# A deeper expert pipe in a fused layer of linear recurrence and routed experts, with the row scatters spaced differently

## Chip, cores and metric

One core of one Trainium2 chip runs the whole layer in one launch, in fp32. The metric is the device time of that launch in microseconds. Lines L1 to L1669 are those of the kernel before.

## What is computed

The input x has 32 sequences of 256 tokens of 128 values, 8192 tokens in all. The reference, cut to what matters:

```python
xn = layernorm(x)
# recurrent branch, per sequence
x_proj, z = split(xn @ W_in.T)                      # 2 x 256 channels
x_conv = silu(causal depthwise conv of 4 taps(x_proj))
x_ssm = x_conv @ W_x.T                              # 16 B, 16 C, 256 dt
dt = softplus(dt_in @ W_dt.T + b_dt); alpha = clip(sigmoid(dt * 0.1), 0.01, 0.99)
h_t = alpha_t * h_(t-1) + (1 - alpha_t) * sigmoid(mean(B)) * x_conv_t
mix = ((h * sigmoid(mean(C)) + D * x_conv) * silu(z)) @ W_out.T
# routed branch, 8 experts, the best 2 of each token
y_e = (silu(xn @ w1[e]) * (xn @ w3[e])) @ w2[e]
out = x + mix + sum over the two chosen e of softmax(logits)[e] * y_e
```

## The kernel before, in words

**Recurrent branch.** The tokens go through in 16 groups of 512. A step of the mixer (`mixer` calls `mix` on each engine) convolves the next group, projects this one, and does the recurrence of the one before; `chain` on VectorE is the recurrence in pieces 0 to 4 (L1278 to L1317), and counts its pieces in s_ch, seven per group. Groups up to 11 are done before the experts; group 11 is held: its gates are copied to held_g (L1073), and its chain pieces 1 to 4 are done by VectorE between the first expert tiles. The rest of the groups come after the experts. `add_out(g)` (L1345 to L1353) adds the result of group g-2 to xacc.

**Routing.** VectorE chooses the two experts of each token and writes tables of slots (`place`, then L1422 to L1458; each `link` adds one to s_dve, 78 before the tables). GpSimd then scatters every token's row to the slots of its two experts in DRAM: 128 indirect transfers in L564 to L568, each held back by `follow(i)` until other engines have come to a given point.

**Expert tiles.** The 16384 pairs of token and expert make 36 tiles of 512 slots (31 whole ones, 4 that two experts share, and a half one). For a tile t the stages are:
- SP loads w1 and w3 of the expert (L391), its rows (L398) and w2 (L426), into two buffers each
- TensorE transposes the rows into the first half of PD (`transp`, L806); ScalarE rounds weights (`round_w`, L1089) and rows (`round_x`, L1112) to a high part, and VectorE takes the low parts (`low_w`, L1485, and `low`, L1472)
- TensorE does `up`: twice six matmuls of 512 columns, into PA (s_h1) and PB (s_h3)
- ScalarE takes silu of PA (`gate`, L1118), VectorE multiplies it with PB into hid (`glu`, L1479)
- TensorE does `down` (L863) into the second half of PD, and VectorE scales it by the router's share into the ring yo of eight tiles (`scale_y`, L1540)
- GpSimd scatters the four blocks of 128 rows of yo to moe_out in DRAM (L571 to L582): 142 indirect transfers in all. The first waits for the scale (s_yc), the other three for `up` and `transp` of later tiles. `match`, `share` and `sum_p` on VectorE prepare the shares and the destinations.

TensorE's order is up(t), transp(t+1), down(t-1); VectorE's is `tile_step_v`, L1543 to L1558:

```python
low_w(t + 1); glu(t); match(t + 1); low(t + 1); share(t + 1); scale_y(t - 1); sum_p(t + 1)
```

**Joining the two.** After the last scatter GpSimd issues 16 accumulating transfers of 512 KB (L587 to L596), one for each of the two expert shares of eight blocks of 1024 tokens. Blocks 6 and 7 are first and go into xacc; VectorE's add of group 14 (block 6) waits for both shares of its block:

```python
if static and (g - 2) // 2 in EARLY:
    ve.wait_ge(s_got[(g - 2) // 2], 16 * TOP_K)
```

The other blocks are accumulated behind that, and SP stores the last blocks at the end.

## Time and profile before

| | |
|---|---|
| median of 3 runs | 484.99 us (484.72 to 485.34) |
| the profiled execution | 485.01 us |
| its span, first to last instruction | 483.2 us |
| granted TensorE clock, mean | 0.962 |
| TensorE matmul / weight load busy | 429.9 us (89%) / 308.6 us (64%) |
| VectorE busy | 394.6 us (82%) |
| ScalarE busy | 290.8 us (60%) |
| GpSimd busy | 313.3 us (65%) |

The busy shares are means over stages: up to 36 us the rows are loaded and normalised, to 222 us the mixer runs beside the row scatters, from 222 to 409 us the expert tiles run, and after them the rest of the mixer and the accumulating transfers. A row that names an engine and a line gives its start, its duration and, in square brackets, how long the engine was idle before it and what released it. Durations of neighbouring rows overlap by about 0.1 us, so the cost of a piece in a full queue is the distance from its start to the next start.

### The profile page before, as it was taken

To read this page: it belongs to the slowest core of one execution; us is meant where nothing else is said; L and a number is where in the kernel's file an instruction comes from. 1 tells how busy PE (TensorE), PEld (TensorE's weight loads), DVE (VectorE), ACT (ScalarE), POOL (GpSimd) and SP (SyncE) were. 2 spreads that over 40 slices of the span, in tenths; PEclk is the share of its full clock that TensorE was granted. 3 is DMA by queue.
4 is the path that set the end of the run, shared out by engine and by line. 5 is a ranking of instruction groups with operands and counts; after the bars stand their busy time and mean duration, and the time that the engine had idled before them with its cause. 6 is when DMAs were issued, how large, how long until landed. Compare 5 with 4: busy or idle time off the path is not lost. (4 is left out here: it accounts for less than half of the span.)

```text
span 483.2 us, 8662 instructions
## 1 busy us (share of the span) xinstructions
PE 429.9 (89%) x2412; PEld 308.6 (64%) x2412; DVE 394.6 (82%) x836; ACT 290.8 (60%) x406; POOL 313.3 (65%) x346
## 2 busy tenths in 40 slices
PE   0989969999999999995999999999999999997633
PEld 0887424555554455544889888898988998553432
DVE  5999985999999999984987767676776875987994
ACT  2773566788888988886444443444434454688530
POOL 4647777777777775740277777777777777746210
PEclk9999989999999999997999999999999999999785
DMA  9951144131121312142567765665555551039996
GB/s 248 297 146 46 51 146 143 47 94 52 51 94 51 94 45 83 46 149 69 154 200 229 227 202 180 185 191 175 176 183 164 183 157 58 12 58 189 197 211 173
DMA packets 48076, 65.91 MB, mean 136 GB/s; under 512 B 8424, under 2 KB 30223, under 8 KB 48048
## 3 DMA queue, kind: packets, MB, share of 16 engines
q1 hardware_dynamic: 35952, 38.51, 27.9%
q0 software_dynamic: 10944, 25.52, 19.6%
q10 hardware_dynamic: 1152, 1.57, 1.1%
q8 instruction: 10, 0.16, 0.1%
q14 instruction: 18, 0.15, 0.1%
HBM read 42.09 MB, written 32.78 MB: 155 GB/s over the span
## 5 line engine op out<-in xcount | busy, mean ns | idle before, releaser
L581 POOL DMA_INDIRECT moe_out<-xnT,dst_u x142 | 146.6, 1033 | 67.5 <-issue 31.7
L567 POOL DMA_INDIRECT moe_in<-xn,slot_u x128 | 133.7, 1044 | 46.0 <-issue 34.8
L1118 ACT ACTIVATE xn<-PA 128x1024 f32<-128x1024 f32 (+1 forms) x36 | 36.5, 1015 | 62.6 <-PE PA L829 55.5
L1479 DVE TENSOR_TENSOR xn<-xn,PB 128x1024 f32<-128x1024 f32 (+1 forms) x36 | 43.4, 1205 | 34.3 <-PE PB L829 30.7
L863 PE MATMUL PD<-xnT,xn 128*128 128x128 f32 x536 | 65.7, 275 | 0.0
L863 PEld LDWEIGHTS PD<-xnT,xn 128*128 128x128 f32 x536 | 62.8, 192 | 0.5 <-issue 0.5
L720 PE MATMUL PA<-xnT,Wtap 128*128 (+4 forms) x128 | 59.4, 608 | 0.0
L707 PE MATMUL PC<-xc,Wc 128*128 128x512 f32 x128 | 58.1, 597 | 0.0
L720 PEld LDWEIGHTS PA<-xnT,Wtap 128*128 128x128 f32 x128 | 25.2, 197 | 32.4 <-issue 32.4
L707 PEld LDWEIGHTS PC<-xc,Wc 128*128 128x128 f32 x128 | 23.6, 194 | 23.7 <-issue 23.7
L1296 DVE TENSOR_TENSOR_SCAN hbuf<-al,gbuf 128x512 f32<-128x512 f32 x32 | 37.4, 1211 | 0.1
L1342 DVE SCALAR_TENSOR_TENSOR acc<-PA,cw,acc 128x510 f32<-128x510 f32 (+2 forms) x48 | 35.4, 738 | 2.5 <-ACT acc L1022 2.3
L1112 ACT ACTIVATE xhi<-PD 128x512 fp32r<-128x512 f32 (+1 forms) x36 | 21.2, 590 | 25.1 <-PE PD L806 25.1
L694 PE MATMUL PB<-WoT,y 128*128 128x128 f32 x240 | 31.0, 283 | 3.8 <-DVE y L1313 3.5
L694 PEld LDWEIGHTS PB<-WoT,y 128*128 128x128 f32 x240 | 28.5, 195 | 7.3 <-DVE y L1313 6.8
L1034 ACT ACTIVATE th<-ebuf,bdt 128x512 f32<-128x512 f32 x32 | 21.3, 713 | 17.3 <-DVE ebuf L1323 17.3
L726 PE MATMUL PB<-xnT,WinT 128*128 (+1 forms) x64 | 30.2, 595 | 1.1 <-ACT bdt L941 1.0
L1540 DVE TENSOR_TENSOR xnT<-PD,slot_p 128x512 f32<-128x512 f32 (+1 forms) x36 | 24.6, 682 | 8.0 <-PE PD L863 7.6
L825 PE MATMUL PA<-xhi,whi 128*128 128x512 f32 x62 | 27.7, 446 | 1.5 <-issue 0.7
L1055 ACT ACTIVATE ebuf<-PC,bdt 128x512 f32<-128x512 f32 x32 | 20.2, 683 | 14.3 <-PE PC L707 14.3
L1089 ACT ACTIVATE whi<-xnT 128x512 fp32r<-128x512 f32 x36 | 22.6, 627 | 8.6 <-issue 4.8
L681 PE MATMUL PD<-ident,tg 128*128 128x128 f32 x128 | 18.5, 293 | 10.0 <-ACT tg L1077 10.0
(214 smaller groups left out, 917.6 us busy)
## 6 DMA issues: line engine op xcount, KB each, us to landing
xnT<-moe_w SPq DMA_DIRECT2D x36, 256.0 KB
xn<-moe_in SPq DMA_DIRECT2D x31, 266.0 KB
out_dram<-moe_out POOLq DMA_DIRECT2D x10, 512.0 KB, 15.4
xnT<-moe_w SPq DMA_DIRECT2D x36, 128.0 KB, 2.1
out_dram<-xacc SPq DMA_DIRECT2D x7, 512.0 KB, 3.5
xacc<-moe_out POOLq DMA_DIRECT2D x6, 512.0 KB, 6.6
moe_out<-xnT,dst_u POOLq DMA_INDIRECT x142
moe_in<-zrow SPq DMA_DIRECT2D x8, 266.0 KB, 3.2
```

What stands on the lines that cost most here:

```text
L567: gp.indirect_dma_start(xs_dram, bass.IndirectOffsetOnAxis(ap=slot_u[:, k, j:j + 1], axis=0), xn_row[:, j, :], None).then_inc(s_scat, 16)
L581: gp.indirect_dma_start(yt_dram, bass.IndirectOffsetOnAxis(ap=dst_u[:, t, j:j + 1], axis=0), yo[t % OUTS][:, j, :], None, bounds_check=PAI ...
L694: last = pe.matmul(PB[:, j * D:(j + 1) * D], y2[:, k, j * P:(j + 1) * P], WoT[:, k, :], start=(k == 0), stop=(k == 1))
L707: last = pe.matmul(PC[:, c_ * GROUP:(c_ + 1) * GROUP], Wc[:, k, c_ * P:(c_ + 1) * P], xc[:, slot, k, :], start=(k == 0), stop=(k == 1))
L720: last = pe.matmul(both[:, :, j:SEQ], Wtap[:, TAPS - 1 - j, :], src[:, :, 0:SEQ - j], start=(j == 0), stop=(j == TAPS - 1))
L726: last = pe.matmul(PB[:, c_ * GROUP:(c_ + 1) * GROUP], WinT[:, INNER + c_ * P:INNER + (c_ + 1) * P], source(g), start=True, stop=True)
L825: pe.matmul(o, whi[:, b, at], xhi[:, b, :], start=True, stop=False)
L863: last = pe.matmul(PD[:, 512 + j * D:512 + (j + 1) * D], hid[b][:, k * SLOTS + j * P:k * SLOTS + (j + 1) * P], (w2x[t - FULL] if mixed and ...
L1118: act.activation(halves(sil, t), halves(PA[:, :], t), ACT.Silu).then_inc(s_sil, 1)
L1296: last = ve.tensor_tensor_scan(hbuf[:, c_, :], al[:, c_, :], gbuf[:, c_, :], 0.0, ALU.mult, ALU.add)
L1342: ve.scalar_tensor_tensor(a_v, p_v[:, :, 0:SEQ - j], cw[:, 1, TAPS - 1 - j:TAPS - j], a_v, ALU.mult, ALU.add).then_inc(s_taps if j == TAPS ...
L1479: ve.tensor_tensor(halves(hid[b], t), halves(sil, t), halves(PB[:, :], t), ALU.mult).then_inc(s_hid, 1)
```

## The change

The expert stages are set further apart. TensorE's order becomes up(t), transp(t+2), down(t-2); the low and high parts are made two tiles ahead (LEAD = 2). `up` takes its two pairs of PSUM banks in turn from three, PA, PB and PC (`PH`), and tile 1 is transposed into PC. silu gets two buffers, hid three, whix and wlox two, the ring yo has six tiles in place of eight, and slot_p has six. In the opening VectorE prepares tiles 0 and 1 before it goes on with the held group, and scales tile t-2 at the end of step t. At the end `down(34)` stands ahead of `convolved(12)` and `down(35)` behind it. SP asks for weights and rows four tiles ahead of the w2 that it asks for next. The loops of TensorE, ScalarE and VectorE have six tiles to a turn. GpSimd's scatters of results wait for `up` one tile later and for `transp` two later than before. `follow` now lets row scatters 18 to 22 go at every fourth link of the tables (21 to 31 at every second before), and from number 30 on ten in each mixer step (nine from number 39 on before).

The diff, cut to what matters:

```diff
-OUTS = 8
+OUTS = 6
+LEAD = 2
+HIDS = 3
...
-        whix = sb("whix", [P, 2 * HID], F32R)
-        wlox = sb("wlox", [P, 2 * HID], F32R)
+        whix = sb("whix", [P, 2, 2 * HID], F32R)
+        wlox = sb("wlox", [P, 2, 2 * HID], F32R)
...
-        sil = in_xn(2600, 1024)
+        sil = [in_xn(2600, 1024), xnT[:, spent + 1536:spent + 2560]]
...
-        hid = [in_xn(3624 + 1024 * b, 1024) for b in range(2)]
+        hid = [in_xn(at, 1024) for at in (3624, 4648, 256)]
...
+        PH = [PA, PB, PC]
...
-            with sp.Fori(0, (FULL - 4) // 2) as i:
-                load_weights(i * 2 + 4, 0)
-                load_down(i * 2 + 2, 0)
-                load_rows(i * 2 + 4, 0)
-                load_weights(i * 2 + 5, 1)
-                load_down(i * 2 + 3, 1)
-                load_rows(i * 2 + 5, 1)
-            t = 2 + (FULL - 4) // 2 * 2
-            load_down(t, t % 2)
-            held = {t + 2: load_up_last(t + 2, t % 2)}
-            load_down(t + 1, (t + 1) % 2)
-            for t in range(t + 2, MOE_TILES):
-                if t + 1 < MOE_TILES:
-                    held[t + 1] = load_up_last(t + 1, (t + 1) % 2)
-                load_down_last(t, t % 2, held[t])
+            for t in range(2):
+                load_weights(t + 4, t)
+                load_rows(t + 4, t)
+            turns = (FULL - 2 * LEAD - 2) // 2
+            with sp.Fori(0, turns) as i:
+                for b in range(2):
+                    load_weights(i * 2 + (6 + b), b)
+                    load_rows(i * 2 + (6 + b), b)
+                    load_down(i * 2 + (2 + b), b)
+            for t in range(2 + 2 * turns, MOE_TILES):
+                u = t + 2 * LEAD
+                if u < FULL:
+                    load_weights(u, u % 2)
+                    load_rows(u, u % 2)
+                elif u < MOE_TILES:
+                    load_up_last(u, u % 2)
+                (load_down if t < FULL else load_down_last)(t, t % 2)
...
-                if 21 <= i < 32:
-                    gp.wait_ge(s_dve, TABLES_AT - 2 + 2 * (i - 21))
-                elif 32 <= i < 34:
+                if 18 <= i < 23:
+                    gp.wait_ge(s_dve, TABLES_AT - 2 + 4 * (i - 18))
+                elif 23 <= i < 25:
                     gp.wait_ge(s_cv, 3)
-                elif i == 34:
+                elif i == 25:
                     gp.wait_ge(s_cv, 4)
-                elif i == 35:
+                elif i == 26:
                     gp.wait_ge(s_taps, 2)
-                elif 36 <= i < 38:
+                elif 27 <= i < 29:
                     gp.wait_ge(s_dt, 1)
-                elif i == 38:
+                elif i == 29:
                     gp.wait_ge(s_cv, 5)
-                elif i >= 39:
-                    gp.wait_ge(s_ch, min(1 + (i - 39) * CHAIN // 9, (STEPS_A - 2) * CHAIN))
+                elif i >= 30:
+                    gp.wait_ge(s_ch, min(1 + (i - 30) * CHAIN // 10, (STEPS_A - 2) * CHAIN))
...
                     if j == 1:
-                        gp.wait_ge(s_h1, min(t + 3, MOE_TILES))
+                        gp.wait_ge(s_h1, min(t + LEAD + 2, MOE_TILES))
                     elif j == 2:
-                        gp.wait_ge(s_h3, min(t + 3, MOE_TILES))
+                        gp.wait_ge(s_h3, min(t + LEAD + 2, MOE_TILES))
                     elif j == 3:
-                        gp.wait_ge(s_T, min(t + 4, MOE_TILES))
+                        gp.wait_ge(s_T, min(t + 2 * LEAD + 2, MOE_TILES))
...
+        def turned(t):
+            return PC[:, 0:SLOTS] if isinstance(t, int) and t == 1 else PD[:, 0:SLOTS]
...
+            def hidden_free(t, m):
+                if isinstance(t, int) and t == 0:
+                    if m == 0:
                         pe.wait_ge(s_taps, STEPS_A + 1)
                         pe.wait_ge(s_c0, STEPS_A + 1)
                     else:
                         pe.wait_ge(s_sz, STEPS_A + 1)
                         pe.wait_ge(s_add, STEPS_A - 1)
+                elif m == 0:
+                    pe.wait_ge(s_hid, t - 1) if not (isinstance(t, int) and t == 1) else pe.wait_ge(s_xlo, LEAD)
+                else:
+                    pe.wait_ge(s_sil, t)
+
+            def up(t, b, r):
+
+                pe.wait_ge(s_wlo, t + 1)
+                pe.wait_ge(s_xhi, t + 1)
+                for m, done in enumerate((s_h1, s_h3)):
+                    hidden_free(t, m)
+                    ps = PH[(2 * r + m) % len(PH)]
...
+            def static_step_pe(t):
+                if t < FULL:
+                    up(t, t % 2, t % len(PH))
+                else:
+                    up_halves(t, t % 2)
+                if t + LEAD < MOE_TILES:
+                    transp(t + LEAD, (t + LEAD) // 2, t % 2)
+                if t >= LEAD:
+                    tile_down(t - LEAD)
+
             pe.wait_ge(s_lt, STEPS_A)
             pe.wait_ge(s_hold, 1)
-
-            transp(0, 0, 0, True)
-            up(0, 0, True)
-            transp(1, 0, 1, False)
-            up(1, 1, False)
-            transp(2, 1, 0, False)
-            down(0, 0, 0, True)
-            with pe.Fori(0, (FULL - 4) // 2) as i:
-                up(i * 2 + 2, 0, False)
-                transp(i * 2 + 3, i + 1, 1, False)
-                down(i * 2 + 1, i, 1, False)
-                up(i * 2 + 3, 1, False)
-                transp(i * 2 + 4, i + 2, 0, False)
-                down(i * 2 + 2, i + 1, 0, False)
-            for t in range(2 + (FULL - 4) // 2 * 2, MOE_TILES):
-                if t < FULL:
-                    up(t, t % 2, False)
-                else:
-                    up_halves(t, t % 2)
-                if t + 1 < MOE_TILES:
-                    transp(t + 1, (t + 1) // 2, (t + 1) % 2, False)
-                down(t - 1, (t - 1) // 2, (t - 1) % 2, False)
-            pe.wait_ge(s_sil, MOE_TILES)
+            transp(0, 0, 0)
+            pe.wait_ge(s_dt, STEPS_A)
+            transp(1, 0, 1)
+            opening = 4
+            turns = (FULL - LEAD - opening) // 6
+            for t in range(opening):
+                static_step_pe(t)
+            with pe.Fori(0, turns) as i:
+                for k in range(6):
+                    t = opening + k
+                    up(i * 6 + t, t % 2, t % len(PH))
+                    transp(i * 6 + (t + LEAD), i * 3 + (t + LEAD) // 2, t % 2)
+                    down(i * 6 + (t - LEAD), i * 3 + (t - LEAD) // 2, t % 2, (t - LEAD) % HIDS)
+            for t in range(opening + 6 * turns, MOE_TILES):
+                static_step_pe(t)
+            tile_down(MOE_TILES - 2)
...
+            pe.wait_ge(s_hid, MOE_TILES - 1)
             convolved(STEPS_A)
-            t = MOE_TILES - 1
-            down(t, t // 2, t % 2, False)
+            tile_down(MOE_TILES - 1)
...
+            def gate(t, b, r):
                 act.wait_ge(s_h1, t + 1)
-                if not first:
-                    act.wait_ge(s_hid, t)
-                act.activation(halves(sil, t), halves(PA[:, :], t), ACT.Silu).then_inc(s_sil, 1)
-
-            def tile_step(t, n, b, more):
-
+                if not (isinstance(t, int) and t < 2):
+                    act.wait_ge(s_hid, t - 1)
+                act.activation(halves(sil[b], t), halves(PH[2 * r % len(PH)][:, :], t), ACT.Silu).then_inc(s_sil, 1)
+
+            def tile_step(t, n, b, r, more):
+
+                gate(t, b, r)
...
-                    round_w(t + 1, n + b, 1 - b, False)
-                gate(t, False)
-                if more and isinstance(t, int) and is_mixed(t + 1):
-                    round_mixed(t + 1, 1 - b)
+                    round_w(t + LEAD, n, b, False)
+                if more and isinstance(t, int) and is_mixed(t + LEAD):
+                    round_mixed(t + LEAD)
                 if more:
-                    round_x(t + 1, 1 - b)
+                    round_x(t + LEAD, b)
+
+            def static_step(t):
+                tile_step(t, (t + LEAD) // 2, t % 2, t % len(PH), t + LEAD < MOE_TILES)
...
+            def glu(t, b, r):
                 ve.wait_ge(s_h3, t + 1)
                 ve.wait_ge(s_sil, t + 1)
-                if not first:
-                    ve.wait_ge(s_y, t - 1)
-                ve.tensor_tensor(halves(hid[b], t), halves(sil, t), halves(PB[:, :], t), ALU.mult).then_inc(s_hid, 1)
+                if not (isinstance(t, int) and t < HIDS):
+                    ve.wait_ge(s_y, t - HIDS + 1)
+                ve.tensor_tensor(halves(hid[r], t), halves(sil[b], t), halves(PH[(2 * r + 1) % len(PH)][:, :], t),
+                                 ALU.mult).then_inc(s_hid, 1)
...
+            def tile_step_v(t, n, k, used):
+
+                u = t + LEAD
+                static = isinstance(t, int)
+                more = not (static and u >= MOE_TILES)
+                b = k % 2
+                if more:
+                    match(u, n, b, False)
+                glu(t, b, k % HIDS)
+                if more:
+                    share(u, b, False)
+                    low_w(u, b, False)
+                    low(u, b, False)
+                    if static and is_mixed(u):
+                        low_mixed(u)
+                if static:
+                    if t >= LEAD:
+                        scale_static(t - LEAD)
+                else:
+                    scale_y(t - LEAD, (k - LEAD) % OUTS, used)
+                if more:
+                    sum_p(u, (k + LEAD) % OUTS)
...
+            match(1, 0, 1, False)
+            share(1, 1, False)
+            sum_p(1, 1)
+            low_w(1, 1, True)
+            low(1, 1, True)
             chain(held, held % SLOT3, 1)
-            for t in range(2):
+            for t in range(3):
                 static_step_v(t)
                 chain(held, held % SLOT3, 2 + t)
-            static_step_v(2)
-            chain(held, held % SLOT3, 4)
-            opening = 2 * OUTS - 2
-            turns = (MOE_TILES - 1 - opening) // OUTS
+            opening = OUTS + LEAD
+            turns = (FULL - LEAD - opening) // OUTS
...
+            scale_static(MOE_TILES - 2)
             g = STEPS_A
             slot = g % SLOT3
             chain(g, slot, 0)
             tap(g, 1)
-            t = MOE_TILES - 1
-            scale_y(t, t % 2, t % OUTS, t // OUTS)
+            scale_static(MOE_TILES - 1)
```

## Rows read from the trace of the kernel before

**Rows 1.** The chain of waits in order of time, its end (start us, us, what)
```profile
425.36 1.85 POOL moe_out L581
...
429.13 5.63 DMA xacc<-moe_out
```

**Rows 2.** Timeline of VectorE at the join (start us, us, engine, line, operation)
```profile
440.53 0.69 DVE L1352 TENSOR_TENSOR xacc<-PB,xacc 128x512 f32<-128x512 f32 x1 [2.86 <-DMA xacc<-moe_out]
```

**Rows 3.** Page, costliest groups: the scatters of results
```profile
L581 POOL DMA_INDIRECT moe_out<-xnT,dst_u x142 | 146.6, 1033 | 67.5 <-issue 31.7
```

**Rows 4.** Timeline of GpSimd, the first scatter of results and an ordinary one
```profile
237.59 1.41 POOL L581 DMA_INDIRECT moe_out<-xnT,dst_u  x1 [24.48 <-PE PA L829]
...
240.60 0.98 POOL L581 DMA_INDIRECT moe_out<-xnT,dst_u  x1 [0.30 <-issue]
```

**Rows 5.** Timeline of TensorE, opening of the experts
```profile
222.47 1.12 PE L806 MATMUL PD<-ident,xn 128*128 128x128 f32 x4 [0.42 <-DVE lgt L1332]
...
240.26 0.48 PE L825 MATMUL PA<-xhi,whi 128*128 128x512 f32 x1
...
243.10 0.60 PE L806 MATMUL PD<-ident,xn 128*128 128x128 f32 x4
...
245.24 0.48 PE L825 MATMUL PA<-xhi,whi 128*128 128x512 f32 x1
```

**Rows 6.** Windows, experts in steady state (busy us of each engine, count)
```profile
300.00:320.00 20.00, 20.00 (x131) 17.80 (x130) 14.57 (x33) 8.65 (x13) 15.39 (x16) 1.00 0.62 185
```

**Rows 7.** Timeline of VectorE, opening of the experts
```profile
229.17 1.22 DVE L1479 TENSOR_TENSOR xn<-xn,PB 128x1024 f32<-128x1024 f32 x1 [2.48 <-PE PB L829]
230.31 0.16 DVE L1512 TENSOR_TENSOR mine<-xn,tile_r 128x8 f32<-128x8 f32 x1
230.39 0.68 DVE L1472 TENSOR_TENSOR xlo<-PD,xhi 128x512 fp32r<-128x512 f32 x1
230.99 0.16 DVE L1521 TENSOR_TENSOR part<-mine,xn 128x8 f32<-128x8 f32 x1
...
231.26 2.33 DVE L1296 TENSOR_TENSOR_SCAN hbuf<-al,gbuf 128x512 f32<-128x512 f32 x2
233.51 0.67 DVE L1485 TENSOR_TENSOR wlo<-xnT,whi 128x512 fp32r<-128x512 f32 x1
234.09 1.21 DVE L1479 TENSOR_TENSOR xn<-xn,PB 128x1024 f32<-128x1024 f32 x1
...
236.05 0.68 DVE L1540 TENSOR_TENSOR xnT<-PD,slot_p 128x512 f32<-128x512 f32 x1
...
236.91 1.21 DVE L1301 SCALAR_TENSOR_TENSOR hbuf<-held_g,hbuf 128x1024 f32<-128x1024 f32 x1
238.04 0.68 DVE L1485 TENSOR_TENSOR wlo<-xnT,whi 128x512 fp32r<-128x512 f32 x1
...
241.47 1.41 DVE L1307 SCALAR_TENSOR_TENSOR hbuf<-xc,dsk,hbuf 128x512 f32<-128x512 f32 x2
...
244.05 0.69 DVE L1485 TENSOR_TENSOR wlo<-xnT,whi 128x512 fp32r<-128x512 f32 x1
```

**Rows 8.** Timeline of VectorE in the tables
```profile
61.24 0.82 DVE L1441 TENSOR_REDUCE al<-xc 128x40 f32<-128x640 f32 x1
61.98 0.82 DVE L1442 TENSOR_TENSOR y<-xc,al 128x640 f32<-128x640 f32 x1
...
65.92 0.38 DVE L1456 CAST eid_i<-al 128x40 int32<-128x40 f32 x1
```

**Rows 9.** Timeline of GpSimd, row scatters beside the tables and the last one
```profile
64.09 0.96 POOL L567 DMA_INDIRECT moe_in<-xn,slot_u  x1 [0.30 <-DVE al L1445]
...
212.16 0.96 POOL L567 DMA_INDIRECT moe_in<-xn,slot_u  x1 [0.30 <-issue]
```

**Rows 10.** Timeline of all engines at one long scatter
```profile
326.65 0.69 DVE L1485 TENSOR_TENSOR wlo<-xnT,whi 128x512 fp32r<-128x512 f32 x1
326.71 1.48 POOL L581 DMA_INDIRECT moe_out<-xnT,dst_u  x1 [0.30 <-DVE xnT L1540]
```

More of the change, by code:

```diff
@@ L401, in load_up_last @@
             def load_up_last(t, b):
-                at = FULL + 2 * (t - FULL) if t >= FULL else t
+                at = FULL + 2 * (t - FULL)
                 e = entry(eid_i, at, EXPERTS - 1)
@@ L797, in _, with transp @@
             mixer(pe, mix, 0, STEPS_A)
-            def transp(t, n, b, first):
+            def transp(t, n, b):
                 pe.wait_ge(s_xs[b], rows_at(t, n))
-                if not first:
+                if not (isinstance(t, int) and t < LEAD):
                     pe.wait_ge(s_xhi, t)
@@ L805, in transp @@
                 for j in range(slots(t) // P):
-                    last = pe.transpose(PD[:, j * P:(j + 1) * P], xs[b][:, j, 0:D], ident[:, :])
+                    last = pe.transpose(turned(t)[:, j * P:(j + 1) * P], xs[b][:, j, 0:D], ident[:, :])
                 last.then_inc(s_T, 1)
-            def up(t, b, first):
-                pe.wait_ge(s_wlo, t + 1)
-                pe.wait_ge(s_xhi, t + 1)
-                for m, (ps, free, done) in enumerate(((PA, s_sil, s_h1), (PB, s_hid, s_h3))):
-                    if not first:
-                        pe.wait_ge(free, t)
-                    elif m == 0:
+            def hidden_free(t, m):
+                if isinstance(t, int) and t == 0:
+                    if m == 0:
                         pe.wait_ge(s_taps, STEPS_A + 1)
@@ L835, in up_halves @@
                 pe.wait_ge(s_xhi, t + 1)
-                hi, lo = (whi[:, b, :], whix[:, :]), (wlo[:, b, :], wlox[:, :])
-                for m, (ps, free, done) in enumerate(((PA, s_sil, s_h1), (PB, s_hid, s_h3))):
-                    pe.wait_ge(free, t)
+                hi, lo = (whi[:, b, :], whix[:, t % 2, :]), (wlo[:, b, :], wlox[:, t % 2, :])
+                for m, done in enumerate((s_h1, s_h3)):
+                    hidden_free(t, m)
+                    ps = PH[(2 * t + m) % len(PH)]
                     for h in range(slots(t) // SUB):
@@ L851, in up_halves, with down @@
                     last.then_inc(done, 1)
-            def down(t, n, b, first):
+            def down(t, n, b, r):
                 mixed = is_mixed(t)
@@ L858, in down @@
                 pe.wait_ge(s_w2[b], n * 16 + 16)
-                if not first:
+                if not (isinstance(t, int) and t == 0):
                     pe.wait_ge(s_yc, t)
```

103 lines of the change are left out of this document (42 added, 61 removed).

## Prediction

> **What bounds the kernel now.** I read the chain of waits first. It is continuous from the scatters of line 581 to the end: the last scatter record ends at 427.21 (425.36 + 1.85), two accumulating transfers follow each other, the first 5.63 us [rows 1], and 11.4 us after the first began, at 440.53, VectorE can add group 14 (line 1352), because block 6 must have both its expert shares first. The timeline says that VectorE had stood for 2.86 us before that add, on this transfer and on nothing else [rows 2]. So at the join the expert results are the late side, and the mixer was ready 2.86 us earlier.
>
> Next I asked what sets the end of the scatters. GpSimd issues 142 of them, from 237.59 to 427.21, that is 189.62 us or 1.335 us each [rows 1, 3]. Their group is 146.6 us of work, 1.033 on average, after 67.5 us idle: 24.48 us before the first [rows 4], and 0.30 before each. An ordinary scatter is 0.98 us with its 0.30, 1.28 to 1.29 us [rows 4]. Four of them cost 5.1 us at the ordinary price, while TensorE takes a tile each 4.98 us (first matmuls at 240.26 and 245.24) [rows 5] and is busy 20.00 us in 20 [rows 6]. GpSimd therefore never catches up with the tiles. **Its end is its start plus 189.6 us**, and the start is the release of tile 0: the scale of its result at 236.05 plus 0.68 [rows 7], with the scatter at 237.59 [rows 4]. What happens to TensorE after that matters only if it costs more than the 2.86 us of slack.
>
> **The deeper pipe: the first result comes later.** This is the term that carries the forecast. Before, VectorE scales tile 0 in the step of tile 1. After, `down(0)` stands in the step of tile 2 and so does its scale, after that step's low halves for tile 4. I walk VectorE's own order from the product of tile 0, which starts at 229.17, and take every piece start to start from [rows 7]. Before, there are until 236.05: products of tiles 0 and 1, matches, low x and shares of tiles 1 and 2, one low w, one sum, the scans of the held group (6.88 us). After, the same run holds three products, three shares, three low w, three low x, two sums, two matches, the scans, and the gate product of line 1301 as well, which `chain(held, 3)` now does ahead of step 2. The difference is:
> one product 1.14 (229.17 to 230.31), one low x 0.60 (230.39 to 230.99), two low w of 0.58 (233.51 to 234.09) 1.16, one share and one sum 0.27 (230.99 to 231.26), line 1301 1.13 (236.91 to 238.04). Sum 4.30 us. Tile 0 is scaled at 240.4.
>
> Is anything else late enough to move it? Only one wait shows. `transp(4)` needs the low half of tile 3 (same PSUM half), which by the same walk ends at 236.7, while `up(2)` is through at 235.4 (the first `up` still ends at 229.1, where VectorE's first product waited for it [rows 7]; then transposes, `up(1)`, transposes and `up(2)`, at 2.84 for an `up` (240.26 to 243.10) and some 0.4 of issue for four transposes [rows 5]). So TensorE stands 1.3 us there. Then transposes 0.6, rounding of x 0.6: 237.9, before VectorE asks for it at 239.8. `down(0)` ends near 239.2, before 240.4. The rows of tile 4 are asked for after its weights, near 233.5, which leaves them three microseconds; the trace shows no landing time for them. TensorE's stall is hidden, since VectorE is the busy one in this stretch. I take +4.3; the ends are +3.7 (the first product starts up to 0.6 earlier, if the first `up` gains by the transposes that now fill the wait ahead of it) and +6.0 (each of six values that cross engines late by 0.3).
>
> GpSimd's later gates move with it: scatter 2, 3 and 4 of a tile now wait for `up(t+3)` and `transp(t+5)`. With `up(3)` from 239.0, these come at 240.6, 241.8 and 242.3, before GpSimd gets there at 243.6, 244.9 and 246.2. Tile 1 is scaled by 246.9 (three more VectorE pieces of the held group, lines 1307 and 1313, 2.58 us from 241.47 to 244.05, stand before it [rows 7]); GpSimd comes for it at 247.7. So it runs without a pause from 241.9: the same 142 scatters at 1.335 end 4.3 later, the two transfers behind them too, and the add is at 444.8.
>
> **TensorE in the middle and at the end.** Three bank pairs and the deeper order remove waits of TensorE, but it has none in the steady stretch [rows 6]. At the end `down(34)` must wait for the scale of tile 33, some 0.9 us with no other work before it. With 1.3 at the start this is 1 to 2 us on the mixer's side, against 2.86 + 4.3 of slack. Cost nothing; if the scatters were not the late side, it would be these 1 to 2 us.
>
> **Ring of six instead of eight.** Scaling tile t now waits for tile t-6's scatters. GpSimd is at 241.9 + 5.34 t and the scale at 240.4 + 4.98 t; tile t-6 is through at about 217 + 5.34 t, and even at t = 35 that is 11 us before the scale. Nothing. The double buffers for silu, hid, whix and wlox cost no instruction. SP issues the same transfers, one tile ahead: weights and rows are asked for two steps of 4.98 before use. Nothing either.
>
> **Thinned row scatters.** Scatters 18 to 22 now wait for links 76 to 92 of VectorE's table code. GpSimd comes to scatter 21 at 64.09 and link 88 (line 1442) is done at 62.8, so these gates let everything through as before [rows 8, 9]. The first that bites is scatter 30, which waits for the first step of group 1, at about 79.3. From there 97 more at the 1.34 of this stretch end at 210 to 211; now the last starts at 212.16 [rows 9]. The first transposes of the experts at 222.47 wait for VectorE's transpose of line 1332, not for the rows [rows 5]. Earlier by 2 us, worth nothing.
> Does thinning free VectorE? In the tables a two-input product over 640 elements and a reduction over 640 take 0.82 us each with scatters beside both [rows 8]. The one that looks swollen is the cast of 40 elements in line 1456, 0.38 us [rows 8]. I take 0, with that 0.4 as the bound of a gain. The Trainium skill, page SBUF — State Buffer, section "Who interferes with whom", says that a VectorE instruction with two SBUF inputs and a GpSimd instruction that reads SBUF exclude each other for a whole instruction, whoever comes first. By that rule each scatter could hold VectorE up for its whole 0.96 us, and thinning them would pay; the 0.82 rows disagree. In the other direction the trace agrees: the scatter at 326.71, 0.06 us after the low w at 326.65, took 1.48 instead of 0.98 [rows 10].
>
> **Sum.** +4.3 (start of the scatters) + 0 + 0 + 0. The profiled execution took 485.01 us, its span being 483.2, and the median of the three runs is 484.99, so the same. Forecast 489.3 us.
>
> **Rivals.**
> A. *The start slips further.* In the opening steps nine values cross between TensorE, ScalarE and VectorE, and VectorE has no idle time to hide a late one. If the walk is wrong by a wait at two or three of them (rows of tile 4 landing late, `transp(4)` later, ScalarE's rounding behind `gate`), the start is +6 to +7.5: 491 to 492.5. For: before, VectorE and TensorE had waits here, the 2.48 us before the first product among them [rows 7]. Against: the walk leaves 1 to 2 us at each. Chance 0.15.
> B. *The scatters get cheaper (faster than before).* The difference of 1.335 to the ordinary 1.285 is 7.1 us over 142, and it comes from meetings with VectorE, like the one of [rows 10]. The new order moves the low w ahead of the scale. If the meetings went away altogether, the chain would end 7.1 - 4.3 = 2.8 earlier, but the mixer's side allows only about 1.5 (2.86 less its own 1 to 2): 483.5. It decides from a gain of 4.3 + 1 on. Against: the product and the low w stay, one each per step, and a period of 5.1 against 4.98 must pass through all phases. Half of it gives 485.8. Chance of ending faster 0.06, of within 0.2% 0.05, and 0.09 for 486 to 488.
> C. *TensorE's side decides.* If TensorE's chain set the end, a pipe that takes away no wait would only cost the 1 to 2 us at its ends: 486.5. Against it stands the 2.86 us wait [rows 2]. Chance 0.04.
> D. *The forecast*, 488 to 491: chance 0.61, the likeliest, so its time is the predicted one.
>
> Two executions of this kernel can be told apart from about 0.2%, 1 us, on. The range 486.0 to 491.8 holds D, the halves of B and C, and half of A. Slower by over 0.2%: 0.61 + 0.15 + 0.09 + 0.04 = 0.89; same 0.05; faster 0.06.
>
> **What would show it.** In the new profile: the scale of tile 0 starts near 240.4 and the first scatter near 241.9; 142 scatters follow with 0.30 between them, at 1.33 on average, and end near 431.5; VectorE waits for the transfer into xacc before the add of group 14 for 5 to 6.5 us instead of 2.86; TensorE's step stays 4.98; the last row scatter ends near 211 and the first transposes of the experts stay at 222.5. If the first scatter is at 238, or if the add waits for TensorE, the forecast is wrong at its root; if the scatters' mean falls to 1.30, B holds.

## The result, and the profile after

The kernel after takes 486.75 us in the median (18 runs), the kernel before, run beside it, 484.45 us (19 runs): ratio 1.0051, 95% interval 1.0037 to 1.0064, 2.3 us slower by the medians and 2.5 by the ratio. Forecast were 489.3 us, range 486.0 to 491.8. The profiled execution took 486.8 us, its span being 484.9. Line numbers are now up to 33 higher: the scatters of results are L586 (before L581), the scale L1563 (L1540), the low part of the weights, "low w", L1508 (L1485).

The result scatters as a group of the page after, against [rows 3]:

```profile
L586 POOL DMA_INDIRECT moe_out<-xnT,dst_u x142 | 144.3, 1016 | 70.5 <-issue 36.5
```

The same 142 instructions are 2.3 us less work: 1016 ns each, not 1033. GpSimd's timeline, against [rows 4]: the first tile's four scatters and the last two of the queue.

```profile
240.30 1.40 POOL L586 DMA_INDIRECT moe_out<-xnT,dst_u  x1 [27.29 <-DVE xnT L1563]
242.01 0.99 POOL L586 DMA_INDIRECT moe_out<-xnT,dst_u  x1 [0.30 <-issue]
243.31 0.99 POOL L586 DMA_INDIRECT moe_out<-xnT,dst_u  x1 [0.30 <-issue]
244.60 0.98 POOL L586 DMA_INDIRECT moe_out<-xnT,dst_u  x1 [0.30 <-issue]
...
424.71 1.84 POOL L586 DMA_INDIRECT moe_out<-xnT,dst_u  x1 [0.30 <-issue]
426.86 0.98 POOL L586 DMA_INDIRECT moe_out<-xnT,dst_u  x1 [0.31 <-issue]
```

The first starts 2.71 us later than before, the queue ends 427.84, only 0.63 later: it is 187.54 us long, not 189.62. VectorE's timeline in the opening, against [rows 7]:

```profile
230.21 2.32 DVE L1317 TENSOR_TENSOR_SCAN hbuf<-al,gbuf 128x512 f32<-128x512 f32 x2
...
235.07 1.20 DVE L1322 SCALAR_TENSOR_TENSOR hbuf<-held_g,hbuf 128x1024 f32<-128x1024 f32 x1
...
236.28 1.20 DVE L1501 TENSOR_TENSOR xn<-xn,PC 128x1024 f32<-128x1024 f32 x1
...
237.56 0.68 DVE L1508 TENSOR_TENSOR wlo<-xnT,whi 128x512 fp32r<-128x512 f32 x1
238.17 0.68 DVE L1493 TENSOR_TENSOR xlo<-PD,xhi 128x512 fp32r<-128x512 f32 x1
238.77 0.67 DVE L1563 TENSOR_TENSOR xnT<-PD,slot_p 128x512 f32<-128x512 f32 x1
239.37 0.14 DVE L1554 TENSOR_REDUCE slot_p<-part 128x4 f32<-128x8 f32 x1
239.43 1.40 DVE L1328 SCALAR_TENSOR_TENSOR hbuf<-xc,dsk,hbuf 128x512 f32<-128x512 f32 x2
```

Tile 0 is scaled at 238.77, behind the third product (236.28) and the third low halves, as the walk had it. TensorE's timeline, against [rows 5]:

```profile
221.14 1.11 PE L814 MATMUL PD<-ident,xn 128*128 128x128 f32 x4 [0.44 <-DVE lgt L1353]
...
235.22 0.63 PE L814 MATMUL PD<-ident,xn 128*128 128x128 f32 x4 [1.02 <-DVE xlo L1493]
...
240.24 0.60 PE L814 MATMUL PD<-ident,xn 128*128 128x128 f32 x4
...
245.22 0.60 PE L814 MATMUL PD<-ident,xn 128*128 128x128 f32 x4
```

The stall before the transposes of tile 4 is there (1.02 us), and the step is 4.98 as before. The whole opening lies 1.33 us earlier, since the first transposes come at 221.14 in place of 222.47. That is no edit's doing: in the kernel before with only a later GpSimd wait (b_hold_first below) they come at 221.56, and over the 14 profiles of this study between 221.14 and 222.77. TensorE's granted clock in the window 70 to 76 us was 0.61 before and 0.79 after. So I count from the first transposes: the scale of tile 0 at 13.58 us before and 17.63 after, **+4.05 us**. That count isn't free of the clock either: from 221 to 230 us, while the first tiles' matmuls run, the granted clock was 0.62 before and 0.72 after, and kernels with the same opening differ by up to 1.35 us in it (table below). The means hold it up: the first scatter starts at 15.25 us in four profiles with the old opening and at 19.31 in five with the new one, 4.06 apart.

At the join, VectorE's timeline and the end of the chain of waits, against [rows 2, 1]:

```profile
441.25 0.69 DVE L1373 TENSOR_TENSOR xacc<-PB,xacc 128x512 f32<-128x512 f32 x1 [4.24 <-DMA xacc<-moe_out]
```
```profile
429.66 5.94 DMA xacc<-moe_out
435.60 0.28 issue
435.88 5.27 DMA xacc<-moe_out
```

VectorE waits 4.24 us there, not 2.86: still the expert results are the late side. From the add to the end of the span it is 43.65 us, before 42.67; across the runs below whose join is alike it is 41.4 to 44.0. TensorE is half idle there (busy 11.74 us in the 24 from 440 to 464), and its granted clock differs from one profile to the next. That the clock makes these differences isn't shown: b_thin_only had 0.78 from 452 to 464 us, the kernel before 0.93, and yet their ends were 42.72 and 42.67 us long. Window after, near the end (PE, PEld, DVE, ACT, POOL, then PEclk, DMA share, GB/s):

```profile
464.00:470.00 6.00, 4.67 (x22) 4.27 (x23) 5.89 (x10) 2.49 (x4) 0.00 (x0) 0.59 1.05 209
```

That is 0.59 of full speed, a mix of its two levels (2.4 and 1.2 GHz); before, it was 0.74 in that window. So the last microsecond of a single profile is not the change's: I compare profiles up to the add, and whole times by medians.

**Where the queue got shorter.** Of each scatter I take what exceeds 0.983 us, the excess, and sum by stretch:

```
us above 0.983 each    start to 260   260 to 385   385 to end     all
before                     1.95          2.10         2.61        6.66
after                      0.40          2.10         1.78        4.29
```

In the steady middle nothing changed. The gain is in the opening, 1.55 us, and at the end, 0.83; a pause of 0.56 us in place of 0.30 behind the fourth scatter takes some back. In the opening before, five scatters were long. Three of them started inside pieces of the held group, the first inside line 1301, from 236.91 [rows 4, 7], the other two like this (timelines of GpSimd and VectorE, in order of time; the piece of line 1307 had run from 241.47 [rows 7]):

```profile
241.89 1.19 POOL L581 DMA_INDIRECT moe_out<-xnT,dst_u  x1 [0.30 <-issue]
242.91 1.23 DVE L1313 TENSOR_TENSOR y<-hbuf,sz 128x1024 f32<-128x1024 f32 x1
243.38 1.62 POOL L581 DMA_INDIRECT moe_out<-xnT,dst_u  x1 [0.30 <-PE PB L829]
```

The other two started inside a low w, at 247.87 (1.18 us) and here:

```profile
251.88 0.69 DVE L1485 TENSOR_TENSOR wlo<-xnT,whi 128x512 fp32r<-128x512 f32 x1
251.94 1.49 POOL L581 DMA_INDIRECT moe_out<-xnT,dst_u  x1 [0.30 <-DVE xnT L1540]
```

After, the scatters start so late that most of the held pieces are over: only the first (240.30, 1.40 us) meets one, and none up to 260 meets a low w. So the opening's gain is 0.85 us from held pieces (1.27 to 0.42) and 0.70 from the low w. The late start alone, in the old order of VectorE (b_hold_first below), leaves 1.26 of the 1.95 us.

At the end, before, the low parts of the weights met three scatters, at 392.63, 395.47 and 397.28, for 1.14 us together; after, they met none, and the mixer's pieces cost 0.27 us more. Where such meetings fall differs from profile to profile: a_pipe_only and a_lowx_twice, with the opening of the kernel after, have 2.25 and 2.76 us past 385 in place of 1.78, and a_lowx_twice has 1.12 in the middle. Only the sum is steady, 4.3 to 4.7 us in four profiles with the new pipe and 6.6 to 6.9 in four with the old.

### The profile page after: what moved, and what is told of

Read it like the earlier page. It is cut to its first block, busy times and chain, and to the rows that moved or that the text cites. A ratio compares the mean times of both kernels' runs of the same rounds, so it can differ in the third digit from the quotient of the medians.

```text
span 484.9 us, 8627 instructions
## 1 busy us (share of the span) xinstructions
PE 431.0 (89%) x2412; PEld 309.9 (64%) x2412; DVE 387.3 (80%) x836; ACT 289.5 (60%) x406; POOL 309.6 (64%) x346
## 4 chain that ended last, share of the span: by engine, by line
PE 45%; DVE 31%; issue 13%; DMA 5%; POOL 3%; ACT 2%; DVEq 0%; SPq 0%; POOLq 0%
PE PD L879 12%; DVE hbuf L1317 6%; PE PB L702 4%; POOL moe_out L586 3%; DVE hbuf L1328 3%; PE PD L814 3%; DVE y L1334 3%; DVE gbuf L1299 3%; DMA xacc<-moe_out 2%; DVE gbuf L1202 2%; PE PA L840 2%; PE PB L840 2%; PE PA L844 2%; PE PB L844 2%; PE PA L841 2%
## 5 line engine op out<-in xcount | busy, mean ns | idle before, releaser
L586 POOL DMA_INDIRECT moe_out<-xnT,dst_u x142 | 144.3, 1016 | 70.5 <-issue 36.5
L702 PE MATMUL PB<-WoT,y 128*128 128x128 f32 x240 | 32.2, 290 | 3.9 <-DVE y L1334 3.6
L702 PEld LDWEIGHTS PB<-WoT,y 128*128 128x128 f32 x240 | 29.6, 201 | 7.4 <-DVE y L1334 7.0
L1563 DVE TENSOR_TENSOR xnT<-PD,slot_p 128x512 f32<-128x512 f32 (+1 forms) x36 | 24.2, 672 | 5.9 <-PE PD L879 5.9
L689 PEld LDWEIGHTS PD<-ident,tg 128*128 128x128 f32 x128 | 15.2, 145 | 18.1 <-ACT tg L1099 12.1
L1344 DVE SCALAR_TENSOR_TENSOR ebuf<-PC,nbdt,ebuf 128x512 f32<-128x512 f32 x32 | 22.4, 741 | 5.1 <-ACT ebuf L1083 5.1
L1508 DVE TENSOR_TENSOR wlo<-xnT,whi 128x512 fp32r<-128x512 f32 x36 | 24.6, 682 | 0.6 <-ACT whi L1111 0.6
L1493 DVE TENSOR_TENSOR xlo<-PD,xhi 128x512 fp32r<-128x512 f32 (+1 forms) x35 | 23.5, 673 | 0.3 <-ACT xhi L1134 0.3
```

Of the source, the lines that this page charges most:

```text
L586: gp.indirect_dma_start(yt_dram, bass.IndirectOffsetOnAxis(ap=dst_u[:, t, j:j + 1], axis=0), yo[t % OUTS][:, j, :], None, bounds_check=PAI ...
L689: last = pe.transpose(rows_n[:, b], tg[:, b, n:n + 1].broadcast_to([P, P]), ident[:, :])
L702: last = pe.matmul(PB[:, j * D:(j + 1) * D], y2[:, k, j * P:(j + 1) * P], WoT[:, k, :], start=(k == 0), stop=(k == 1))
L1508: ve.tensor_tensor(wlo[:, b, :], w13[b], whi[:, b, :].bitcast(F32), ALU.subtract).then_inc(s_wlo, 1)
L1563: ve.tensor_tensor(yo[ring][:, 0:n, :], PD[:, 512:512 + n * D].rearrange("p (j d) -> p j d", j=n), slot_p[:, ring, 0:n].unsqueeze(2).broad ...
```

## The experiments

Each was timed in five rounds beside the kernel before on its own chip. "Start" is first transposes to first result scatter, "length" first scatter to the end of the last, "add" first transposes to the add of group 14, with VectorE's wait ahead of it; all from the profiled execution. Names with a_ are built on the kernel after, with b_ on the kernel before, whose medians beside them were 484.63 (first four), 484.52 (next four) and 485.26 us (last four); each group of four had a chip of its own.

```
                   us median  ratio [95%]             start  length   add [wait]
before              484.45    -                       15.12  189.62  218.06 [2.86]
after               486.75    1.0051 [1.0037,1.0064]  19.16  187.54  220.11 [4.24]
a_pipe_only         487.24    1.0049 [1.0031,1.0068]  18.64  187.91  219.77 [4.05]
b_thin_only         484.56    0.9999 [0.9985,1.0013]  14.98  189.67  218.26 [3.15]
b_hold_first        489.94    1.0100 [1.0081,1.0119]  20.48  189.20  222.98 [6.96]
a_first_early       487.95    1.0058 [1.0037,1.0079]  16.41  191.30  221.30 [4.42]
a_held_late         485.46    1.0019 [1.0002,1.0036]  16.38  188.34  217.60 [3.71]
b_low_moved         485.84    1.0024 [1.0007,1.0041]  15.54  188.51  219.42 [0.17, on TensorE]
b_six_late          492.15    1.0156 [1.0135,1.0176]  15.79  189.72  216.14 [0.17, on TensorE]
a_six_late          493.14    1.0168 [1.0145,1.0192]  19.86  187.55  216.74 [0.17, on TensorE]
a_low_twice         495.86    1.0212 [1.0196,1.0228]  19.99  196.85  230.72 [14.07]
a_lowx_twice        486.41    1.0019 [1.0010,1.0029]  18.89  187.49  219.73 [4.18]
b_six_first         485.25    1.0002 [0.9989,1.0015]  15.11  189.63  217.97 [2.76]
a_held_six          486.33    1.0024 [1.0012,1.0037]  17.49  188.51  219.54 [4.37]
```

**The two parts apart.** a_pipe_only is the kernel after with `follow` of before, b_thin_only the kernel before with `follow` of after:

```diff
-                if 18 <= i < 23:
-                    gp.wait_ge(s_dve, TABLES_AT - 2 + 4 * (i - 18))
+                if 21 <= i < 32:
+                    gp.wait_ge(s_dve, TABLES_AT - 2 + 2 * (i - 21))
...
```

> The changed kernel with the spacing of the row scatters as before (follow undone). Theory 1 (the new pipe alone makes the difference, through the start of the result scatters): as the changed kernel, 486.7 us within 1 us, ratio to before 1.005; first result scatter about 17.8 us after the first expert transposes' 1.3 (240.3 to 241.6 on the span), 142 scatters in 187 to 188 us. Rival (thinning speeds the front up by the 1.3 us by which the changed kernel's experts began earlier): 488.0, ratio 1.008, first expert transposes at 222.5 in the profile.

> The kernel before with the new spacing of the row scatters alone. Theory 1: no difference, ratio 1.000 within 0.002. Rival (the 1.3 us that the experts began earlier come from the thinning): ratio 0.997, first expert transposes at 221.1 instead of 222.5.

The pipe alone is the whole slowdown (1.0049), the thinning alone nothing (0.9999).

**The start alone.** b_hold_first: the kernel before, whose first result scatter waits for tile 1's scale too.

```diff
-                gp.wait_ge(s_yc, t + 1)
+                gp.wait_ge(s_yc, max(t + 1, 2))
```

> The kernel before, with the first result scatter held until tile 1 is scaled as well (one wait on a constant), nothing else. Theory 1 (the result scatters are a queue without gaps whose end is start plus length): the first starts at 242.1 instead of 237.6 and the time rises by 4.5 less what the opening meetings with VectorE saved (up to 1.0), so by 3.5 to 4.5 us, ratio 1.007 to 1.009, and VectorE's wait before the add of group 14 is 6.4 to 7.4 us. Rival (TensorE's and VectorE's side sets the end, the scatters only look late): under 1 us slower.

The start moves by 5.36 us, the length stays within 0.4, the add comes 4.92 later and the time grows by 5.3, where 3.5 to 4.5 was expected. On the clock of the span the first scatter starts at 242.04, as expected, 4.45 later than before, and the add is 4.01 later. The rest is not explained: this profile's first transposes were 0.91 earlier, its granted clock from 221 to 230 us was 0.55 (0.62 before), and from the add to the end it took 43.96 us (42.67). A late start goes through to the end, nearly one for one up to the add.

**The start taken back.** a_first_early: `down(0)` ahead of the transposes of tile 4, scale of tile 0 a step earlier.

```diff
+                if t == LEAD:
+                    tile_down(t - LEAD)
                 if t + LEAD < MOE_TILES:
                     transp(t + LEAD, (t + LEAD) // 2, t % 2)
-                if t >= LEAD:
+                if t > LEAD:
                     tile_down(t - LEAD)
...
-                    if t >= LEAD:
+                    if t == LEAD - 1:
+                        scale_static(0)
+                    elif t > LEAD:
                         scale_static(t - LEAD)
```

> The changed kernel, with down of tile 0 ahead of the transposes of tile 4 in TensorE's step 2, and tile 0 scaled at the end of VectorE's step 1, ahead of the held group's next piece. Theory 1: the first result scatter starts at 237.4 to 237.9 (in a run whose first expert transposes are at 221.1), 2.4 to 2.9 us earlier, and the time falls by as much: 484.0 to 484.4, level with before or 0.1% under it. Rival (the loss lies elsewhere): stays at 486 to 487.

A miss, and a useful one. The first scatter did come 2.75 us sooner behind the transposes, but GpSimd then ran dry (its timeline; the last row shown is the fifth scatter):

```profile
237.72 1.21 POOL L586 DMA_INDIRECT moe_out<-xnT,dst_u  x1 [24.55 <-DVE xnT L1565]
...
242.19 1.96 POOL L586 DMA_INDIRECT moe_out<-xnT,dst_u  x1 [0.67 <-issue]
247.28 0.98 POOL L586 DMA_INDIRECT moe_out<-xnT,dst_u  x1 [3.14 <-DVE xnT L1565]
```

Tile 1's scale came at 245.76 only; two pieces of the held group (from 240.62, 1.40 + 1.23 us) stood in front of it. What counts is not the first scatter, but the last moment at which GpSimd has nothing to do. From the scatter behind the last pause to the end of the queue it is 181.74 us here (from 247.28) and 181.70 in the kernel after (from 246.14).

a_held_late therefore leaves the pipe as it is and moves three of the held pieces behind steps 2, 4 and 5:

```diff
             for t in range(3):
                 static_step_v(t)
-                chain(held, held % SLOT3, 2 + t)
+            chain(held, held % SLOT3, 2)
             opening = OUTS + LEAD
...
             for t in range(3, opening):
                 static_step_v(t)
+                if 4 <= t < 6:
+                    chain(held, held % SLOT3, t - 1)
```

> The kernel after, with three of the pieces of the held group (scans, second gate, skip and product: 2.32, 1.20, 1.40 + 1.23 us on VectorE) moved out of its first three steps, behind steps 2, 4 and 5. Theory (the end is set by the gapless queue of result scatters, and its start by what VectorE has ahead of the scale of tile 0): TensorE no longer stands before the transposes of tile 4, the first scale comes about 1.9 us earlier, the first result scatter at some 238.4 us in place of 240.3 and no gap behind the first tile's four; 484.7 us, ratio to the kernel before 1.000, 0.996 to 1.002. Rival (TensorE's second step of lead alone sets the first scale): the first scatter stays within 0.7 us of 240.3 and the time at 486.7, ratio 1.005.

Start 16.38 us (2.78 less than after) and no gap, as expected; the add at 217.60 would be level with the kernel before. Not all of the start is won, for the pieces meet scatters again: length 188.34, excess 5.37 in place of 4.29 us. The median is 485.46 us, ratio 1.0019, where 484.7 was expected. But how much of that is the edit's isn't shown. a_held_six, below, has it too, and there the start is 17.49 and the add 219.54, with a granted clock of 0.62 from 221 to 230 us in place of 0.81. Its ratio, 1.0024, is no better than the 1.0019 of a_lowx_twice on the same chip, whose opening is that of the kernel after. The edit brings the start forward; that it pays in time remains open.

**What stretches a scatter.** b_low_moved: in the kernel before, `low_w(t + 1)` behind `glu(t)`.

```diff
-                if not last:
-                    low_w(t + 1, 1 - b, early and t == 0)
                 glu(t, b, early)
                 if not last:
+                    low_w(t + 1, 1 - b, early and t == 0)
```

> The kernel before, with the low part of the weights taken behind the product of silu and up instead of ahead of it. Theory (a scatter that starts beside that subtraction is stretched from 0.98 us to 1.3 to 1.5 us, and the deeper pipe won 2.1 us of its queue because the order of VectorE's work moved those meetings): the excess of the 142 result scatters over 0.983 us each falls from 6.66 to about 4.5 us and the time by as much, 482.4 to 483.2 us, ratio 0.996. Rival (the meetings are as many wherever the subtraction stands, and the shorter queue comes from the steadier pace of the pipe): excess 6 to 7.5 us, ratio 1.000. A later start of the first scatter by up to 0.6 us would hide part of a gain, and is seen in the trace.

Half a miss. The excess fell by 1.08, not by the 2.2 expected, and all of it in the opening (1.95 to 0.84); from 260 to 385 it stayed (2.10 and 2.02). And the time rose: TensorE now waits 3.0 us for low w in three places (0.7 before), and it is TensorE that the add of group 14 waits for.

The next two run on the kernel after, with one VectorE instruction more for each of tiles 10 to 35, alike in shape and time; one has both inputs in SBUF, the other has one in PSUM. a_low_twice:

```diff
+                if not isinstance(t, int) or t >= OUTS + 2 * LEAD:
+                    ve.tensor_tensor(spare[:, :], w13[b], whi[:, b, :].bitcast(F32), ALU.subtract)
                 ve.tensor_tensor(wlo[:, b, :], w13[b], whi[:, b, :].bitcast(F32), ALU.subtract).then_inc(s_wlo, 1)
```

> The kernel after, in which VectorE makes the subtraction for the low part of the weights (two inputs in SBUF, 0.69 us) once more into a spare buffer, for tiles 10 to 35: 26 instructions more. Theory (such an instruction stretches a scatter that starts beside it from 0.98 to 1.3 to 1.5 us): the steady meetings, 5 in the profile after with 2.3 us of excess, about double; the excess of the 142 scatters rises from 4.3 to 6 to 7.5 us and the time by 1.5 to 3 us, 488.3 to 489.8 us, ratio 1.008 to 1.011. Rival (the stretches come with the packets in flight or the pipe's pace, and VectorE's work does not matter): excess 4 to 4.8 us, 486.7 us, ratio 1.005.

a_lowx_twice, in `low`, the same with an input in PSUM:

```diff
+                if not isinstance(t, int) or t >= OUTS + 2 * LEAD:
+                    ve.tensor_tensor(spare[:, 0:slots(t)], turned(t)[:, 0:slots(t)], xhi[:, b, 0:slots(t)].bitcast(F32),
+                                     ALU.subtract)
```

> The kernel after, in which VectorE makes the subtraction for the low part of x (one input in PSUM, one in SBUF, 0.69 us) once more into a spare buffer, for the same 26 tiles: as much work more on VectorE in the same steps, with one input in SBUF in place of two. Theory (it is the second SBUF input that counts): excess stays at 4 to 4.8 us, 486.7 us, ratio 1.005. Rival (any 0.69 us more of VectorE shifts its work against the scatters, or lengthens the pipe): the excess or the time rises as in the run with the weights' subtraction.

The groups of the two pages:

```profile
L587 POOL DMA_INDIRECT moe_out<-xnT,dst_u x142 | 153.6, 1082 | 71.4 <-issue 35.6
```
```profile
L587 POOL DMA_INDIRECT moe_out<-xnT,dst_u x142 | 144.2, 1016 | 69.0 <-issue 38.1
```

With PSUM the scatters are what they were (1016 ns, excess 4.26). With two inputs in SBUF 26 instructions more cost 9.4 us of excess (13.71) and 9.45 us of time against the PSUM run on the same chip (495.86 less 486.41), three to six times what I expected. The timelines of that kernel, both engines, show why:

```profile
298.01 0.98 POOL L587 DMA_INDIRECT moe_out<-xnT,dst_u  x1 [0.30 <-PE PD L815]
...
298.67 0.68 DVE L1510 TENSOR_TENSOR spare<-xnT,whi 128x512 fp32r<-128x512 f32 x1
299.27 0.68 DVE L1511 TENSOR_TENSOR wlo<-xnT,whi 128x512 fp32r<-128x512 f32 x1
...
299.30 1.51 POOL L587 DMA_INDIRECT moe_out<-xnT,dst_u  x1 [0.31 <-issue]
...
303.56 0.68 DVE L1510 TENSOR_TENSOR spare<-xnT,whi 128x512 fp32r<-128x512 f32 x1
303.69 1.41 POOL L587 DMA_INDIRECT moe_out<-xnT,dst_u  x1 [0.30 <-issue]
...
309.27 1.43 POOL L587 DMA_INDIRECT moe_out<-xnT,dst_u  x1 [0.31 <-issue]
```

A scatter that starts inside such an instruction is longer by what is left of it, less 0.12 us: 0.65 left and 0.53 longer at 299.30, 0.55 and 0.43 at 303.69, and in the kernel before 0.63 and 0.50 [rows 10].

So, as I read it, what counts is the share of GpSimd's rhythm of 1.285 us that the instruction covers. One low w (0.68) covers half: in the steady stretch after, the long scatters stand at 271.92, 296.76, 316.63, 341.64 and 366.56, mostly one in 25 us, which is 19 scatters to five steps of TensorE's 4.98: a scatter that is pushed out of the low w comes a little later in each following step, until it meets the low w again. From 276 to 292 us in the kernel after the scatter starts 0.56, 0.39, 0.23 and 0.12 us ahead of the low w, and at 296.76 it starts 0.03 behind it. Two in a row cover all of it, so every step has its meeting: between 299.30 and 309.27, 9.97 us or two steps, there are seven scatters.

The Trainium skill, page SBUF — State Buffer, section "Who interferes with whom", calls the pair of ports that VectorE and GpSimd share an exclusive lock, and says that the order of issue decides who blocks. For the scatter that comes second the trace agrees; the other way round it doesn't, for the VectorE instruction at 298.67 started inside the scatter of 298.01 (0.98 us) and took its 0.68 us, and so did all 17 low w that started inside a scatter in the kernel after between 268 and 380 us (0.68 or 0.69).

**The join.** b_six_late and a_six_late take block 6 off the join; its shares are added behind the groups it belongs to.

```diff
-SUMS = ((6, 7), (0, 1, 2, 3, 4, 5))
-EARLY = (6, 7)
+SUMS = ((7,), (0, 1, 2, 3, 4, 5, 6))
+EARLY = (7,)
```

> The kernel before, with the transfers of block 6's results taken off the join: only block 7 (which no further group waits on at its start) goes first, block 6 is added last, behind the groups that it belongs to. It measures what the group's add waits on TensorE's and VectorE's side. Theory (the add of group 14 stands 2.86 us for the two transfers of block 6 and everything behind it is as long): the add of group 14 comes at about 437.7 us and the time falls by 2.9 us to 481.6, ratio 0.994. Rival (the store of block 6 at the very end becomes last): the time falls by less than 1 us or rises, and the last store ends behind the last add's.

> The kernel after with the same change. Theory: the add of group 14 stood 4.24 us and comes about 4.2 us earlier, at 437.0 us: 482.5 us, ratio 0.995 to 0.996; were TensorE's side of the join later than before by the extra step of lead (rival C of the prediction), it would come out behind the kernel before with this change by over 1 us.

The rival came true: block 6's first transfer now waits for an add at 459 to 462, and the last stores are issued at 482.39 and 485.33 us in b_six_late, whose last add was over at 476.5. The measurement held all the same. Without the transfers the add stands at 216.14 us before and 216.74 after, on TensorE's side: the slack at the join was 1.9 us before and 3.4 after. The 0.6 us between the two, from one profile each, is no more than profiles of one opening differ by. The medians, 1.0 us apart, say nothing on it, as the last stores set them.

b_six_first and a_held_six (the latter on a_held_late) put both shares of block 6 first, `SUMS = ((6,), (7, 0, 1, 2, 3, 4, 5))`:

> The kernel before, with both shares of block 6 put ahead of block 7's first share in the queue of accumulating transfers. Theory (the add of group 14 waits for block 6's second share, which waits for the first share; block 7's share runs beside the first and slows it): the second share is issued up to 1 us earlier, the add comes 0.5 to 1.5 us earlier, and TensorE's side of the join has 1.9 us of room (join at 216.14 us behind the first expert transposes in the run with block 6 last, 218.06 before): 483.4 us, ratio 0.997 to 0.998. Rival (each share is held by its own latency, not by its neighbour): ratio 1.000; and block 7's shares, later now, could be what the last adds wait for.

> The kernel after with the three held pieces moved (as in the run of that edit, 485.46 us) and block 6's two shares first. Theory: the two gains add, 485.5 less 0.5 to 1.5 us: 484.4 us, ratio 0.999 to 1.001, so it is level with the kernel before and some 0.5 per cent ahead of the kernel after. Rival: no gain from the order of the shares, 485.5.

No gain. Alone, the first share's transfer let the second be issued 5.72 us after it (429.16 to 434.88), with block 7's beside it 5.92 (429.13 to 435.05), and the add stayed (440.48, before 440.53). No version of mine beats the kernel before.

## Why the prediction was right, and where its size was off

- **What bounds it: right.** A later start arrives at the end (b_hold_first), the add waits for the transfers in both kernels, and rival C is excluded: TensorE's side is 3.4 us early.
- **The time: right in its direction, about half in its size.** 2.3 us were measured for 4.3. The median of 486.75 lies in the stretch of 486 to 488, to which the prediction gave a chance of 0.09, and not in the 488 to 491 of D, which had 0.61; the stated range holds it only because its lower end reaches that far down. (That range was said to hold half of B, but B's half was priced at 485.8, below it.) Rival C's 486.5 would fit the time as well; what excludes it are the waits and a_six_late.
- **Start, +4.3: right.** +4.05 us in the scale; the first scatter starts at 18.6 to 20.0 us in five profiles with the pipe as it is, at 15.0 to 15.8 in four of the old one. The product chain, line 1301, the low halves and TensorE's stall (1.02 for 1.3) stood where the walk put them, and `down(34)` waits 0.9 us as said. The clock times were 1.3 to 1.6 early, for the front came early.
- **"The same 142 scatters at 1.335 end 4.3 later": the term that failed.** The length is 187.5 to 187.9 in four profiles with the pipe, 189.6 to 189.7 in four without: -2.0 us, in the kernel after 1.321 each for 1.335. So a part of rival B, under a third of its 7.1 us, happened beside D; the mean stayed above the 1.30 that was to be B's sign. B's reason was only partly right: in the steady stretch all phases are indeed passed through, as the argument against it said, and nothing was won there. Two thirds were won at the opening, over half of that from held-group pieces that the late start leaves behind and the rest from two meetings with a low w that didn't come about. The last third was won past 385 us, where the low parts met no scatter any more; I have no experiment on why. I had priced a late start as a pure shift; it also shifts what it collides with. In the first pair of profiles start +4.04 and length -2.08 make +1.96; the add moved by 1.5 to 2.1 (219.77 and 220.11 against 218.06 and 218.26), the median by 2.3.
- **No pause of GpSimd: nearly right.** There is one of 0.56 us, where 0.30 is usual, behind the fourth scatter. Tile 1's scale had started at 244.63, and 0.86 us lie from the end of tile 0's scale to its scatter, so this is the wait for tile 1's scale.
- **Ring of six, deeper weights: nothing to see,** as said. **The mixer's side:** at most 0.6 us seen, said 1 to 2.
- **Thinning, 0: right** (b_thin_only), but not its detail. GpSimd stands 2.50 us at 78.13, as it should, yet the last row scatter ended at 213.01, not 210 to 211. I had overlooked one wait, which the kernel before has too (3.15 us at 192.80): after, GpSimd stands 3.15 us before the scatter at 193.51, for VectorE's line 1328. Without it the 98 scatters from 78.13 on run at 1.35 us each, near the 1.34 of the walk.
- **Open:** a_lowx_twice, whose start, length and add are those of the kernel after, came out at 1.0019, below the interval of 1.0037 to 1.0064 of the kernel after, measured in another session. So the ratio seems to carry some 0.2 to 0.3% of chip or session besides its interval. That the pipe costs time doesn't hang on it, for a_pipe_only and a_lowx_twice, on different chips, are both slower with their whole intervals; the split of a_held_late's gain against the kernel after does in part (by profile, add to add, it is 2.5 us; by medians 1.3; and a_held_six shows neither).

## What to carry to other kernels

When one queue without gaps sets the end, look for the last moment at which it runs dry, and price the change in two terms: how much later that moment is, and what the shifted queue now meets. A deeper pipe pays its depth in VectorE's order of work before the first result, and it wins nothing where TensorE has no wait to lose. To tell whether VectorE's work costs GpSimd time, double one instruction and put its input in PSUM in the control; but take the answer as yes or no, for the second instruction here cost four times what the first did.

## What the hardware showed

One VectorE instruction with two SBUF inputs in each 4.98 us step costs the scatters mostly 0.5 us per 25 us, two in a row 0.96 us per 10: doubling it raised the price some five times (2.10 to 10.21 us between 260 and 385 us). Before, after and with the instruction moved the steady price was 2.10, 2.10 and 2.02 us: the drift between the two rhythms finds the meeting wherever it stands. It isn't a constant, though. In a_lowx_twice it was 1.12 us in the same stretch: there the first meetings came 30 us apart (272.09, 302.04 and 331.95) and cost 0.3 us each.
